# Experts' results scaled on eviction and added to token-ordered rows by accumulating DMAs

### Which function is being tuned?

```python
mla_out = ao @ o_w + o_b
probs = jax.nn.softmax(mla_out @ router_w + router_b, axis=-1)
topw, topi = jax.lax.top_k(probs, TOPK)                       # TOPK = 2 of E = 8 experts
topw = topw / (topw.sum(-1, keepdims=True) + 1e-08)
combine = jnp.sum(jax.nn.one_hot(topi, E, dtype=probs.dtype) * topw[..., None], axis=-2)
h1 = jnp.einsum('bsd,edf->ebsf', mla_out, w1) + b1[:, None, None, :]
h1 = jax.nn.gelu(h1, approximate=False)
h2 = jnp.einsum('ebsf,efd->ebsd', h1, w2) + b2[:, None, None, :]
moe_out = jnp.einsum('bse,ebsd->bsd', combine, h2)
return hs + 0.3 * moe_out
```

### What does the change do?

Each scattered row is two values longer and carries its weight and its token's number; the places and weights are no longer stored. The four scatters of a batch no longer wait for one another, and the padding behind the regions is written once all scatters have landed. The residual goes into `result_scratch`, in the order of tokens. In the loop, VectorE copies the weights and row numbers out of the loaded rows (in `low_rows`), ScalarE scales the results as it evicts them, in four pieces in place of two, and GpSimd adds them to `result_scratch` by four indirect DMAs with an add, between its two operations on the next block's weights. The number of landed adds is awaited in `low_rows`, in the eviction and before each block's adds. The placement of rows (`places_of_rows`), the gathers and the sums at the end are gone; two DMAs from HBM to HBM copy the result to the output. At the start eight DMAs clear spare rows. The diff, cut to its core:

```diff
-        resid_dram = nc.dram_tensor("resid_scratch", (B, P, SC, D), F32).ap()
-        meta_dram = nc.dram_tensor("meta_scratch", (B, P, 4, SC), F32).ap()
-
-        rows_dram = nc.dram_tensor("rows_scratch", (NONE + ROWS, LAT), F32).ap()
+        result_dram = nc.dram_tensor("result_scratch", (TOKENS + ROWS, D), F32).ap()
+
+        rows_dram = nc.dram_tensor("rows_scratch", (NONE + ROWS, ROW), F32).ap()
...
+        CLEARS = 2 * ROWS // P
+        ADDED = 16 * CLEARS
...
-                    wait(sp, b, (vector_f, "meta"))
-                    sp.dma_start(meta_dram[b], meta[:]).then_inc(stored, 16)
                     wait(sp, b, (vector_f, "resid_b2"))
-                    sp.dma_start(resid_dram[b], resid[:]).then_inc(stored, 16)
+                    sp.dma_start(result_dram[bass.ds(b * S, S), :].rearrange("(c p) d -> p c d", p=P), resid[:]).then_inc(stored, 16)
...
-                    pool.wait_ge(scattered, b * (16 * 2 * SC) + (16 * n + 16))
-                    wait(pool, b, (vector_f, "rowi"), (pool_f, f"scatter{n - 1}") if n else (pool_f, f"scatter{2 * SC - 1}", 1))
-                    nc.gpsimd.tensor_tensor(gate[:, 0:1], eps2[:, 0:1], eps2[:, 0:1], ALU.add).then_inc(
-                        pool_f.sem, pool_f.one(f"scatter{n}"))
+                    if n == 0:
+                        wait(pool, b, (vector_f, "ao"))
+                        nc.gpsimd.tensor_tensor(rows_out[:, 1, :, 0:LAT], rows_out[:, 0, :, 0:LAT],
+                                                one[:].unsqueeze(1).to_broadcast([P, SC, LAT]), ALU.mult).then_inc(
+                            pool_f.sem, pool_f.one("twice"))
+                        wait(pool, b, (vector_f, "rowi"), (pool_f, "twice"), (pool_f, "gate", 1))
+                        nc.gpsimd.tensor_tensor(gate[:, 0:1], eps2[:, 0:1], eps2[:, 0:1], ALU.add).then_inc(
+                            pool_f.sem, pool_f.one("gate"))
                     nc.gpsimd.indirect_dma_start(out=rows_dram, out_offset=bass.IndirectOffsetOnAxis(ap=rowi[:, k, s:s + 1], axis=0),
-                                                 in_=ao[:, s].rearrange("p h k -> p (h k)"), in_offset=None,
+                                                 in_=rows_out[:, k, s], in_offset=None,
                                                  compute_op=ALU.bypass).then_inc(scattered, 16)
...
+                for n in range(CLEARS):
+                    pool.dma_start(result_dram[TOKENS + n * P // 2:TOKENS + (n + 1) * P // 2, :].rearrange("r (h d) -> (r h) d", h=2),
+                                   resid[:, 0, 0:P]).then_inc(added, 16)
+                pool.wait_ge(added, ADDED)
+                pool.wait_ge(scattered, 16)
+                nc.gpsimd.memset(gate[:, 1:2], 0.0).then_inc(pool_n.sem, pool_n.n)
...
-                act.wait_ge(tables, 2)
-                act.dma_start(rows_dram[NONE:NONE + ROWS, :].rearrange("(p c) d -> p (c d)", p=P), padding[:]).then_inc(padded, 16)
+                act.wait_ge(tables, 1)
+                act.wait_ge(scattered, B * (16 * 2 * SC) + 16)
                 for e in range(E):
                     end = act.value_load(endi[0:1, e:e + 1], min_val=0, max_val=NONE - ROWS)
-                    act.dma_start(rows_dram[bass.ds(end, ROWS), :].rearrange("(p c) d -> p (c d)", p=P), padding[:]).then_inc(padded, 16)
+                    act.dma_start(rows_dram[bass.ds(end, ROWS), :].rearrange("(p c) d -> p (c d)", p=P),
+                                  padding[:].rearrange("p c d -> p (c d)")).then_inc(padded, 16)
...
+                    nc.vector.tensor_copy(rows_out[:, :, :, LAT], meta[:, 2:4]).then_inc(sem_, one("weight"))
+                    nc.vector.tensor_scalar(rows_out[:, :, :, LAT + 1], rows_out[:, :, :, LAT + 1], float(S), None,
+                                            ALU.add).then_inc(sem_, one("token"))
                     nc.vector.tensor_copy(rowi[:], meta[:, 0:2]).then_inc(sem_, one("rowi"))
...
+            def y_free(j):
+
+                return j * (16 * RC) + (ADDED - 16 * RC)
+
+            def copy_out(queue, half):
+                n = TOKENS // 2
+                queue.dma_start(out.rearrange("b s d -> (b s) d")[half * n:(half + 1) * n].rearrange("(p c) d -> p (c d)", p=P),
+                                result_dram[half * n:(half + 1) * n].rearrange("(p c) d -> p (c d)", p=P)).then_inc(out_done, 16)
...
+                sp.wait_ge(added, ADDED + 16 * RC * BLOCKS)
+                copy_out(sp, 0)
+                sp.wait_ge(out_done, 32)
...
-                def gather(b, q):
-
-                    wait(pool, b, (vector_g, "picks"), (vector_t, f"sum{2 * SC - 1}", 4), (pool_t, "gate", 1))
-                    nc.gpsimd.tensor_tensor(spare[:, 22:23], spare[:, 23:24], spare[:, 23:24], ALU.add).then_inc(
-                        pool_t.sem, pool_t.one("gate"))
-                    for s in range(SC):
-                        for k in range(2):
-                            nc.gpsimd.indirect_dma_start(
-                                out=got[:, q, 2 * s + k], out_offset=None, in_=y_dram,
-                                in_offset=bass.IndirectOffsetOnAxis(ap=picks[:, q, k, s:s + 1], axis=0),
-                                compute_op=ALU.bypass).then_inc(gathered[q], 16)
...
+                def add_rows(j, i, par):
+                    wait(pool, j, (scalar_b, f"y{RC - 1}"), (vector_p, "to_rows"), (pool_b, "gate", 1))
+                    pool.wait_ge(added, j * (16 * RC) + ADDED)
+                    nc.gpsimd.tensor_tensor(gate[:, 0:1], gate[:, 1:2], gate[:, 1:2], ALU.add).then_inc(
+                        pool_b.sem, pool_b.one("gate"))
+                    for k in range(RC):
+                        nc.gpsimd.indirect_dma_start(
+                            out=result_dram, out_offset=bass.IndirectOffsetOnAxis(ap=to_rows[:, par, k:k + 1], axis=0),
+                            in_=y[:, par, k], in_offset=None, compute_op=ALU.add).then_inc(added, 16)
+
+                def step(this, following, before):
                     if following:
-                        low_parts(*following)
-
-                nc.gpsimd.memset(spare[:, 22:24], 0.0).then_inc(pool_t.sem, pool_t.n)
+                        low_w1(*following)
+                    if before:
+                        add_rows(*before)
+                    if following:
+                        low_w2(*following)
...
+                low_w1(0, 0, 0)
+                low_w2(0, 0, 0)
+                step((0, 0, 0), (1, 0, 1), None)
+                pool.wait_ge(stored, stores_done(B - 1))
+                pool.wait_ge(padded, 16 * E)
+                pairs = (BLOCKS - 3) // 2
+                with pool.Fori(0, pairs) as i:
+                    step((2 * i + 1, i, 1), (2 * i + 2, i + 1, 0), (2 * i, i, 0))
+                    step((2 * i + 2, i + 1, 0), (2 * i + 3, i + 1, 1), (2 * i + 1, i, 1))
+                last = 2 * pairs + 1
+                step((last, pairs, 1), (last + 1, pairs + 1, 0), (last - 1, pairs, 0))
+                step((last + 1, pairs + 1, 0), None, (last, pairs, 1))
+                add_rows(last + 1, pairs + 1, 0)
...
-                    for h in range(2):
-
-                        act.wait_ge(y_out, 16 * j + 16)
-                        wait(act, j, (tensor_b, "h2_3"))
-                        nc.scalar.copy(y[:, h * 2 * D:(h + 1) * 2 * D], psum[6 + h][:]).then_inc(
-                            scalar_b.sem, scalar_b.one(f"y{h}"))
+                    act.wait_ge(added, y_free(j))
+                    wait(act, j, (tensor_b, "h2_3"), (vector_p, "weights"))
+                    for k in range(RC):
+                        nc.scalar.activation(y[:, this[2], k], psum[6 + k // 2][:, (k % 2) * D:(k % 2 + 1) * D], ACT.Identity,
+                                             scale=weights[:, this[2], k:k + 1]).then_inc(scalar_b.sem, scalar_b.one(f"y{k}"))

                 act.wait_ge(tables, TABLES)
                 block_loop(act, first, step)
+                act.wait_ge(added, ADDED + 16 * RC * BLOCKS)
+                copy_out(act, 1)
...
                 def low_rows(j, i, par):
+                    dve.wait_ge(rows_in[par], 16 * i + 16)
+                    wait(dve, j, (scalar_b, f"y{RC - 1}", 2), (vector_p, "rT_lo", 1))
+                    nc.vector.tensor_copy(weights[:, par], rows[:, par, :, LAT]).then_inc(vector_p.sem, vector_p.one("weights"))
+                    dve.wait_ge(added, y_free(j))
+                    nc.vector.tensor_copy(to_rows[:, par], rows[:, par, :, LAT + 1]).then_inc(vector_p.sem, vector_p.one("to_rows"))
                     wait(dve, j, (scalar_p, "rT_hi"))
                     nc.vector.tensor_tensor(rT[:, par, 1], psum[0][:], rT[:, par, 0].bitcast(F32), ALU.subtract).then_inc(
                         vector_p.sem, vector_p.one("rT_lo"))
...
-                    places_of_rows()

                 def step(this, following, after):
```

More of the change, by code:

```diff
@@ L27 @@
 LAT = FH * KPH
+ROW = LAT + 2
 QW = D // FH
@@ L92 @@
 AHEAD = {"n": 2, "x": 1, "f": 0}
```

(151 more changed lines are left out.)

42 lines of the change are left out of this document (5 added, 37 removed).

### Where does the old version spend its time?

One profiled execution on the slowest core, in us unless ns is written; L12 is line 12 of the kernel. 1 busy time (PEld: TensorE's weight loads), 2 busy tenths in 40 slices (PEclk: granted clock), 3 DMA queues, 4 the chain that ended last, 5 costly groups with the idle time before them and its releaser, 6 DMA issues. The chain is left out here.

```text
span 1812.2 us, 37029 instructions
## 1 busy us (share of the span) xinstructions
PE 1540.4 (85%) x11068; PEld 1308.7 (72%) x11068; DVE 1165.5 (64%) x2519; ACT 902.1 (50%) x2515; POOL 421.6 (23%) x459
## 2 busy tenths in 40 slices
PE   5689999999999999999999999999997559999700
PEld 4577788878887878877888878787886448878600
DVE  3256766677667667676766676676665547777533
ACT  2247464655556464646565555647463335555400
POOL 0121212112121213121211212021212023333375
PEclk9896978787786969687877879696876569999955
DMA  7100000000000000000000000000000154444355
GB/s 217 66 9 7 26 0 25 0 25 3 22 6 19 19 6 25 0 25 0 25 2 23 5 20 19 6 19 0 18 1 13 40 155 139 157 156 140 112 157 182
DMA packets 63764, 85.76 MB, mean 47 GB/s; under 512 B 14344, under 2 KB 42896, under 8 KB 63536
## 3 DMA queue, kind: packets, MB, share of 16 engines
q1 hardware_dynamic: 57120, 69.96, 12.3%
q0 software_dynamic: 5312, 12.98, 2.3%
q10 hardware_dynamic: 1296, 2.36, 0.3%
HBM read 55.97 MB, written 29.31 MB: 47 GB/s over the span
## 5 line engine op out<-in xcount | busy, mean ns | idle before, releaser
L534 POOL TENSOR_TENSOR probs<-probs,invs 128x480 f32<-128x480 f32 x128 | 125.7, 988 | 747.1 <-DVE invs L989 747.1
L747 PE MATMUL bank<-ident,fprobs 128*128 128x128 f32 x1024 | 253.8, 404 | 0.8 <-ACT fprobs L882 0.8
L1052 DVE TENSOR_REDUCE fnegmax<-bank 128x2 f32<-128x512 f32 x256 | 173.6, 688 | 121.9 <-PE bank L739 118.7
L882 ACT ACTIVATE fprobs<-bank,fnegmax 128x256 f32<-128x256 f32 x512 | 208.6, 478 | 61.4 <-DVE fnegmax L1052 33.5
L889 ACT CAST fPT<-bank 128x512 f16<-128x512 f32 x256 | 149.5, 591 | 125.8 <-PE bank L747 84.1
L847 ACT ACTIVATE probs<-bank,negmax 128x120 f32<-128x120 f32 x512 | 179.2, 378 | 39.7 <-DVE negmax L984 39.7
L747 PEld LDWEIGHTS bank<-ident,fprobs 128*128 128x128 f32 x1024 | 173.8, 205 | 28.6 <-ACT fPT L889 13.0
L949 DVE TENSOR_TENSOR fPT<-bank,fPT 128x512 f16<-128x512 f32 x256 | 172.3, 679 | 34.3 <-ACT fPT L889 34.3
L739 PE MATMUL bank<-QK 32*128 32x256 f32 x512 | 170.1, 448 | 11.3 <-ACT QK L875 10.4
L148 PE MATMUL moe_bank<-w_parts,gelu_parts 128*128 128x256 f32 x1104 | 150.4, 290 | 18.1 <-DVE gelu_parts L1499 18.1
L148 PEld LDWEIGHTS moe_bank<-w_parts,gelu_parts 128*128 128x128 f32 x1104 | 137.6, 193 | 36.2 <-DVE gelu_parts L1499 35.5
(11 more groups left out here) (227 smaller groups left out, 2899.4 us busy)
## 6 DMA issues: line engine op xcount, KB each, us to landing
w_raw<-in_L_ffn_w SPq DMA_DIRECT2D x23, 512.0 KB, 3.9
experts_scratch<-expert_out SPq DMA_DIRECT2D x23, 512.0 KB, 2.6
rows_in<-rows_scratch SPq DMA_DIRECT2D x23, 256.0 KB, 2.7
w_raw<-w_scratch SPq DMA_DIRECT2D x23, 256.0 KB, 2.8
w_raw_all<-in_L_ffn_w SPq DMA_DIRECT2D x4, 1024.0 KB, 15.8
x_in_tile<-in_x SPq DMA_DIRECT2D x16, 256.0 KB, 2.7
x_plus_bo<-in_x SPq DMA_DIRECT2D x16, 256.0 KB, 2.8
resid_scratch<-resid SPq DMA_DIRECT2D x16, 256.0 KB
```

What stands on the lines that cost most here:

```text
L534: nc.gpsimd.tensor_tensor(at, at, invs[:, j].unsqueeze(2).to_broadcast([P, 4, T]), ALU.mult).then_inc(pool_x.sem, pool_x.one(f"probs{j}"))
L747: last = nc.tensor.transpose(to[:, k * S + c * P:k * S + (c + 1) * P], fprobs[:, h % 4, c, k * P:(k + 1) * P], ident[:])
L882: last = nc.scalar.activation(fprobs[:, h % 4, c], tile_of(f"f:sc{h}")[:, c * S:(c + 1) * S], ACT.Exp, bias=fneg[:, c, h:h + 1])
L1052: nc.vector.tensor_reduce(fneg[:, :, h], tile_of(f"f:sc{h}")[:].rearrange("p (c s) -> p c s", c=SC), AX, ALU.max, negate=True).then_inc(ve ...
```

### How fast was the old version?

| what | value |
|---|---|
| time, median of 3 runs (lowest to highest) | 1819.17 us (1814.62 to 1820.15) |
| time of the profiled execution | 1814.21 us |
| its span in the profile | 1812.2 us |
| PE busy (share of the span) | 1540.4 us (85%) |
| DVE busy | 1165.5 us (64%) |
| ACT busy | 902.1 us (50%) |
| POOL busy | 421.6 us (23%) |

### Did it help?

Run time went up by 10.0%.

The changed kernel takes 2006.02 us (median of 10 runs, 1986.04 to 2009.14) against 1819.66 us before: a ratio of 1.1001 with a 95% interval of 1.095 to 1.1053. It is 9 to 10% slower. Executions of both kernels come with a shorter or a longer start, some 20 to 26 us apart (before 1815 to 1820 or 1841 to 1846, after 1986 to 1988 or 2006 to 2009); the ratio sets mostly long ones after against short ones before, like with like it is about 1.09, and both profiles shown here have the short one. The profiled execution after took 1984.28 us with a span of 1982.4 us, so the spans differ by 1982.4 - 1812.2 = 170.2 us.

A forecast was written before the change was run, and what follows sets the result against it. The prediction took a cycle through VectorE's wait for landed adds to bound the loop, at 20.3 us a block. 1819 + 201 (loop) - 70 (tail) - 7 (placement) + 12 (start) = 1955 us, range 1905 to 2020.

The forecast's parts named there:

- The ring through VectorE's wait: Steady loop: low rows wait for adds issued in the same step, a cycle of 20.3 us, about 9.6 us more per block.
- TensorE's clock in the idle time: Loop: TensorE's clock may fall while it idles; a halved clock would take the time above 2000 us.
- The tail: After the last eviction: about 98 us become issue, landing and a 4 MB copy (20 us), together 28: -70 us.
- Placing the rows: Before the first block: placing rows held it up from 1472.30 to 1479.67; removing that saves 7 us.
- the start, +12 us: Clearing rows at the start, the padding behind the scatters and longer rows add some 12 us.
- If the adds did not hold VectorE: Loop: adds land without holding VectorE, about 10.5 us per block, time near 1755 us; chance of faster put at 0.06.
- The sum: Whole kernel: 1819 + 201 - 70 - 7 + 12 = 1955 us.
- the loop's +201: Steady loop: twenty-one blocks (2 to 22) pay about 9.6 us each, +201 us.

### Why was the prediction right, and where its terms were off?

The main cause of the slowdown is one wait in the loop. VectorE begins a step by copying the next block's row numbers and there waits for the previous block's adds to land; GpSimd issues those adds in the same step. So VectorE stood still at that copy for 254.4 us, and with it everything behind it in the step. With the copy moved to the end of VectorE's step, and every add kept, the stretch from the first load of rows to the last eviction fell from 486.0 to 288.4 us (254.6 us before the change) and the time from 2006.02 to 1799.5 us. So 197.6 of the 231.4 us that the blocks had lost are shown to be this wait. The rest is the adds' own cost, since with the copy moved and the DMAs writing plainly besides the stretch takes 250.0 us; most likely it is GpSimd's time to issue them, as GpSimd was busy for 88% of the loop with the copy moved.

- *The ring through VectorE's wait, 20 us a block.* The forecast followed one turn of the loop from one landing of adds to the next. Right in kind, each link found in the trace; small in size: the mean is 21.63 us. The links from the landing over the products and the eviction to the low part of the next block's first weight were put at 13.3 us and measured 12.5 in one block of the trace; the time up to the fourth issue and its landing were taken from gathers (3.84 and 2.7 us) and measured 5.61 and 3.89. These two are the mis-sized terms. A DMA that adds cost GpSimd 1.57 us and not about 0.95, and landed after a median of 3.8 us. With plain writes in place of the adds, and nothing else changed, the loop went from 21.63 to 19.35 us a block, which shows the adds' share directly.
- *TensorE's clock in the idle time.* Named as a risk, and found: the granted clock was 0.73 between 1500 and 1900 us, where it had been 1.00 in the loop before. The first row below is that stretch; the others follow one landing, at 1722.13. The columns are busy us and counts of PE, PEld, DVE, ACT, POOL, then granted clock, DMA share and GB/s:

```profile
1500.00:1900.00 400.00, 209.21 (x1169) 187.45 (x1170) 98.67 (x206) 111.47 (x199) 186.69 (x129) 0.73 0.39 75
1713.00:1722.80 9.80, 0.00 (x0) 0.00 (x0) 0.67 (x2) 0.06 (x1) 8.26 (x5) 0.70 0.50 54
1723.00:1727.00 4.00, 3.85 (x15) 3.56 (x16) 3.10 (x6) 0.69 (x1) 0.00 (x0) 0.50 0.74 209
1727.00:1734.00 7.00, 7.00 (x50) 6.36 (x50) 1.29 (x3) 4.91 (x10) 1.45 (x2) 0.99 0.09 31
```

  Nearly ten microseconds without a matmul, then four at 0.50, which is 1.2 GHz, then 2.4 GHz. Three 128x512 products took 1.65 us at 1700.77 and 0.85 at 1727.13. That lies inside the 7.5 us from low rows to the eviction. Before the change the same stretch took 7.3 us at the full clock, but two of VectorE's casts then ran beside GpSimd's weight work and took 0.94 and 2.62 us (at 1604.71 and 1606.29), where they now take 0.42. So the lower clock costs, and the casts give back, some 2 to 3 us each, an estimate from these rows; the two nearly cancel.
- *The tail, 98 us to 28: -70 us.* Right in the total, 98.6 us became 28.2, but by two errors that cancel, which is luck. The two copies of the output, 2 MB each and side by side, took 14.4 and 15.3 us where 20 were allowed for both, an estimate for which no row was given; the last adds ahead of them took 12.5 us (1954.21 to 1966.73) where 8 were allowed.
- *Placing the rows, -7 us, and the start, +12 us.* The first load of rows came 9.2 us later (1458.98 to 1468.21). GpSimd's first work on the statistics, now behind the clears, came 5.0 us later (72.15 to 77.20); at TensorE's first work on the self-attention's probabilities the delay was 11.0 us (142.1 to 153.1), with a granted clock of 0.50 in place of 1.00 between 100 and 110 us. The placement lies inside the blocks' stretch: from the first load of rows to the first eviction it was 27.3 us before (1458.98 to 1486.28) and 23.0 after (1468.21 to 1491.22), so leaving it out gave about 4.3 us.
- *If the adds did not hold VectorE, about 10.5 us a block and 1755 us.* This strongest way to the other side named the right condition, but was too cheap: with the copy moved the pace is 12.08 us and the time 1799.5 us. GpSimd then is on the chain of work that sets the time, with adds and weights that come to about 11 us a block; with plain writes besides, 2.4 us less of it, the pace was 10.26 us.
- *The sum.* Between the two profiled executions the stretches moved by +9.2, +231.4 and -70.4 us, 170.2 us in all; the forecast had +12, +194 (the loop's +201 less the placement's 7) and -70, 136 us in all. So the loop is the term that was too small: 21 blocks at 11.2 us more each, in place of 9.6, are 235 us. The medians lie 186 us apart and not 170; the 16 us more lie, as far as the runs' times tell, in the kernel's start and not in what the change does. With them 2006.02 us lies in the upper part of the range.

Could the wait simply be dropped? The copy overwrites the row numbers that the adds of two blocks earlier read, so some order must stay; it can stand later, or the buffer be deeper (the latter was not tried). GpSimd's own wait, that the earlier block's adds have landed, is a matter of the result: the Trainium skill, "DMA: Bandwidth & Descriptors", section "Rules for kernel authors", says that an accumulating DMA reads its destination and writes it later, with nothing holding the bytes in between, so that another write that lands in between is lost. No run here took that wait away.

### What carries over to other kernels?

When work is moved into a pipelined loop, draw each new wait with the step in which it is met and the step in which what it waits for is issued. If an in-order engine meets it at the head of the step that also issues it, the step's whole length plus issue and landing becomes the period, however idle every engine looks: here 21.63 in place of 10.43 us, and moving one small copy to the end of the step gave back 85% of what the blocks had lost. Then count what the issuing engine has to do in each step, since that is the next limit.

### What did the runs show of the hardware?

- An indirect DMA of 128 rows of 1 KB cost GpSimd 1.57 us to issue when it adds and 0.96 us when it writes plainly, from the same rows to the same rows; the fourth of a block landed 3.9 us after its start when adding and 2.5 us when writing plainly.
- A copy of 128x4 numbers on VectorE took 0.17 us alone and 1.38 us beside a GpSimd subtraction of 128x1024, ending with it (1714.32 and 1714.28). By the Trainium skill, "SBUF — State Buffer", section "Who interferes with whom", copies and casts of VectorE can take a port pair that GpSimd shares, and whoever comes first holds it for its whole instruction; the trace agrees.
- Two copies from HBM to HBM, 4.2 MB together on two queues, landed within 15.3 us, 274 GB/s.
